# Order on VectorE in a gated recurrence: xh times sine ahead of the scaled cosine, and the carry behind the low halves

### What is the reference?

```python
xh = x @ w_in + b_in                       # x: layer-normed rows, xh: 1024 wide
gate_x = sigmoid(bdl(xh, w_gx, b_gx))      # block-diagonal, 8 blocks
gate_a = sigmoid(bdl(xh, w_ga, b_ga))
log_a = -8.0 * gate_a * softplus(a_real_param)
a = exp(complex(log_a, a_imag_param * gate_a))
xc = complex(xh[..., :512], xh[..., 512:]) * gate_x * sqrt(max(1 - exp(2 * log_a), 1e-6))
h = scan(h[s] = a[s] * h[s - 1] + xc[s])   # along each sequence
y = concat(h.real, h.imag) @ w_out + b_out
x1 = x + layernorm(y)
```

### What was edited?

Two orders on VectorE change. The product of xh with the scaled sine comes ahead of the product that forms the scaled cosine, which waits for ScalarE's cosine. The carry is taken after the low halves of the transposed rows, not ahead of them.

```diff
@@ rotate_products(t)
                 dve.tensor_tensor(turns[:], gain[:], sin[:], ALU.mult).then_inc(gsin_done, 1)
-                dve.wait_ge(cos_done, t + 1)
-                dve.tensor_tensor(frac[:], gain[:], cos[:], ALU.mult).then_inc(gcos_done, 1)
                 dve.wait_ge(gsin_done, t + 1)
                 wait(dve, h_done, 2 * t)
                 dve.tensor_tensor(halves(cross), halves(xh), both(turns), ALU.mult).then_inc(cross_done, 1)
+                dve.wait_ge(cos_done, t + 1)
+                dve.tensor_tensor(frac[:], gain[:], cos[:], ALU.mult).then_inc(gcos_done, 1)
                 dve.wait_ge(gcos_done, t + 1)
                 dve.wait_ge(cross_done, t + 1)
                 dve.tensor_tensor(halves(xh), halves(xh), both(frac), ALU.mult).then_inc(fwd_mul_done, 1)
@@ recur(t)
                 dve.tensor_tensor(h[:, 1], h[:, 1], cross[:, 0], ALU.add).then_inc(h_done, 1)
+
+            def keep_last(t):
+
                 dve.wait_ge(h_done, 2 * (t + 1))
                 at = slice(t + 1, t + 2) if isinstance(t, int) else bass.ds(t + 1, 1)
                 dve.tensor_scalar(carry[:], h[:, :, :, T - 1], keep[:, at], None, ALU.mult).then_inc(carry_done, 1)
@@ step(t)
                     recur(t)
                 if not (isinstance(t, int) and t >= NT - 2):
                     xt_low(t + 2, range(G))
+                if not last(t):
+                    keep_last(t)
                 if isinstance(t, int) and t == NT - 2:
                     ffn_statistics()
```

### What did one profiled run look like?

The page is one execution under the profiler, slowest core; times in us unless marked ns, Lnnn a source line. Parts: engine busy times, 40 slices in busy tenths (PEclk is TensorE's granted clock), DMA queues, the critical chain, the costliest instruction groups (busy, mean ns, idle before and its releaser), DMA issues.

```text
span 2820.7 us, 29480 instructions
## 1 busy us (share of the span) xinstructions
PE 2752.7 (98%) x11136; PEld 2056.1 (73%) x11136; DVE 1456.3 (52%) x1546; ACT 1302.5 (46%) x2017; POOL 243.0 (9%) x446
## 2 busy tenths in 40 slices
PE   6899999999999899999999999999999999999998
PEld 4466555666555458888888888888888888888887
DVE  6999999999999963332232222222322223233222
ACT  7878888888887632331331322322223223133122
POOL 0100001100001100010010100100100001001000
PEclk9999999999999899999999999999999999999999
DMA  3011111112110241100100100100010010011000
GB/s 128 15 45 67 67 45 45 45 59 74 45 45 30 84 133 38 60 31 1 53 20 19 49 12 31 45 16 31 26 35 31 1 60 30 1 56 34 1 15 16
DMA packets 57856, 115.43 MB, mean 41 GB/s; under 512 B 3947, under 2 KB 4081, under 8 KB 57493
## 3 DMA queue, kind: packets, MB, share of 16 engines
q1 hardware_dynamic: 57748, 113.96, 11.6%
HBM read 80.40 MB, written 33.55 MB: 40 GB/s over the span
## 4 chain that ended last, share of the span: by engine, by line
PE 63%; DVE 0%; DMA 0%; POOL 0%; ACT 0%; issue 0%; POOLq 0%; DVEq 0%; ACTq 0%
PE psum L1248 12%; PE psum L1250 12%; PE psum L1249 12%; PE psum L1302 8%; PE psum L1300 8%; PE psum L1301 8%; PE psum L1242 1%; PE psum L1299 0%; DMA stage<-in_sw 0%; DVE sw_lo L1450 0%; DVE rows L1498 0%; DVE w_lo L1450 0%; POOL y_sc L1192 0%; ACT sw_hi L1354 0%; ACT psum L1399 0%
## 5 line engine op out<-in xcount | busy, mean ns | idle before, releaser
L1466 DVE TENSOR_TENSOR hid_lo<-psum,hid_hi 128x512 fp32r<-128x512 f32 x256 | 177.0, 691 | 553.6 <-ACT hid_hi L1388 553.5
L1459 DVE SCALAR_TENSOR_TENSOR psum<-psum,b_s,xn 128x512 f32<-128x512 f32 x128 | 97.2, 759 | 689.1 <-PE psum L1250 687.7
L489 PE MATMUL psum<-wout,h 128*128 128x512 f32 x960 | 422.2, 595 | 5.5 <-DVE xt_lo L740 5.5
L1248 PE MATMUL psum<-xt_hi,sw_hi 128*128 128x512 f32 x1024 | 398.5, 389 | 0.2 <-DVE sw_lo L1450 0.2
L1250 PE MATMUL psum<-xt_hi,sw_lo 128*128 128x512 f32 x1024 | 398.3, 389 | 0.0
L1249 PE MATMUL psum<-xt_lo,sw_hi 128*128 128x512 f32 x1024 | 398.3, 389 | 0.0
L489 PEld LDWEIGHTS psum<-wout,h 128*128 128x128 f32 x960 | 181.7, 190 | 229.1 <-issue 219.7
L1388 ACT ACTIVATE hid_hi<-psum 128x512 fp32r<-128x512 f32 x256 | 153.2, 598 | 363.6 <-DVE psum L1459 359.6
L1362 ACT ACTIVATE xn<-psum,b_s 128x512 f32<-128x512 f32 x128 | 88.3, 690 | 460.3 <-PE psum L1250 460.3
L463 PE MATMUL psum<-xt_hi,w_hi 128*128 128x512 f32 x512 | 234.0, 457 | 13.1 <-DVE xt_lo L740 9.9
L1371 ACT ACTIVATE psum<-psum,b_r 128x512 f32<-128x512 f32 x128 | 84.5, 660 | 317.3 <-PE psum L1250 316.0
(11 more groups left out here) (172 smaller groups left out, 4685.7 us busy)
## 6 DMA issues: line engine op xcount, KB each, us to landing
rows<-in_x SPq DMA_DIRECT2D x32, 1024.0 KB, 5.7
stage<-in_w SPq DMA_DIRECT2D x72, 256.0 KB, 3.3
x_rows<-rows SPq DMA_DIRECT2D x16, 1024.0 KB, 4.3
rows<-x_rows SPq DMA_DIRECT2D x16, 1024.0 KB, 5.6
out_rows<-rows SPq DMA_DIRECT2D x16, 1024.0 KB, 4.2
stage<-in_sw SPq DMA_DIRECT2D x24, 256.0 KB, 3.4
h<-in_w_in SPq DMA_DIRECT2D x1, 2048.0 KB, 10.4
wout<-in_w_out SPq DMA_DIRECT2D x1, 2048.0 KB, 12.4
```

Of the source, the lines that this page charges most:

```text
L489: mm = pe.matmul(bank, h[:, k // KC, k % KC, j * P:(j + 1) * P], wout[:, k], start=(k == 0 and not bias_first), stop=(k == HC - 1 and bias ...
L1248: pe.matmul(bank, w_hi[:, kc, at], xt_hi[:, kc], start=(kc == 0), stop=False)
L1466: dve.tensor_tensor(hid_lo[:, k % 2], bank, hid_hi[:, k % 2].bitcast(F32), ALU.subtract).then_inc(hid_lo_done, 1)
```

### How fast was the old version?

| | |
|---|---|
| median of three runs | 2823.57 us (2822.76 to 2823.81) |
| profiled execution | 2822.48 us, span 2820.7 us |
| TensorE (PE) matmul, busy | 2752.7 us, 98% of the span |
| VectorE (DVE), busy | 1456.3 us, 52% |
| ScalarE (ACT), busy | 1302.5 us, 46% |
| GpSimd (POOL), busy | 243.0 us, 9% |
| mean granted TensorE clock | 0.991 of full speed |

### Did it help?

Run time stayed within half a per cent, down by 0.31%.

The changed kernel takes 2814.59 us (median of eight runs, 2814.08 to 2814.72) against 2823.16 us for the kernel before beside it: ratio 0.9969, 95% interval 0.9959 to 0.9978. The profiled execution took 2814.67 us with a span of 2812.9 us.

What follows compares the result with a forecast made beforehand. The prediction took TensorE as the bound, 59.89 us busy of a 59.90 us tile, with VectorE nearly full at 57.62 us. Terms 1.8 + 1.5 + 1.0 + 0.8 = 5.1 us won gave 2818.5 us, range 2815.5 to 2822.5.

Steps and rivals of the forecast that it cites:

- only the waits can be won: Where the change acts: only TensorE's waits for VectorE at a tile's end can be won; nothing is removed, only reordered.
- the 2.89 us wait for the low halves: After the first tile, ahead of the output projection: sine product covers 1.48 us, carry's move 0.3 us; about 1.8 us goes.
- Waits in the loop: TensorE's 0.28 us wait for low halves, once in two tiles, estimated six times, vanishes: 1.5 us.
- The wait behind the loop: After the last loop tile, TensorE's 1.04 us wait goes; VectorE gains about 1.8 us there if the cosine is as late.
- The step that failed: Last tile: transposes ahead of the output product hang on TensorE and GpSimd, so no more than 0.84 us goes.
- the wait for h: Last tile: TensorE's 0.84 us wait for h, the most that can go there, entered as 0.8 us.
- The way in which the time would have come out slower: Last tile: shifted gaps keep the 0.83 granted clock low twice as long, 10 us more against 5 won: 2828.5 us; slower 0.06.

### Why the change won more than forecast

The forecast was 2818.5 us, 5.1 us won; 8.6 us were. The main cause is as foreseen: TensorE works nearly without a pause and only loses where VectorE ends a tile late, and the product of xh with the sine fills the time in which VectorE stood for the cosine. With that order alone and the carry left in place the kernel takes 2814.87 us; with the carry's move alone 2821.67 us, which is not clear of no difference. The size was not foreseen: of the 3.5 us won beyond the forecast, 1.49 us are time at the lower clock behind a wait, which the forecast put at nothing with its words that only the waits can be won, and 1.2 us come at the last tile, where it set a bound of 0.84 us and 2.02 us went. VectorE does not set the pace of each tile: in the loop 1.70 us went in eleven tiles, 0.15 us in each, although VectorE's wait for the cosine alone, gone now, was 0.34 us in such a tile.

The terms of the forecast, one by one, by starts of TensorE's products in the two traces:

- First tile, the 2.89 us wait for the low halves cut by 1.8 us: 1.79 us. Right: VectorE began the low halves 1.78 us earlier, counted from TensorE's first projection of the next tile. That no wait was left was not foreseen: TensorE came 1.01 us later to this point. Of that, 0.81 us lie ahead of the first gate product, as GpSimd's two small operations that make the scales of the rows took 5.89 us with the new order of VectorE's products and 5.10 us with the old one.
- Waits in the loop, six of 0.28 us, put at 1.5 us: 1.70 us. Right (the six waits before were 1.6 us in all). Here each part of the change suffices (652.10 us with the products' order alone, 652.05 us with the carry's move alone, 651.97 us with both, 653.67 us before), so it isn't the carry that is needed for it.
- The wait behind the loop, 1.0 us: 1.11 us. Right, and the products' order did it: with the carry's move alone the wait stays at 1.05 us. It counts only because the last two tiles got faster too: with the old order of the products in those two alone the wait is gone, and they take 106.11 us and not the 105.00 us of the kernel before.
- **The missing term: the clock behind the wait after the first tile, 1.49 us.** Before, TensorE stood 2.89 us and then ran at a granted clock of 0.61 and 0.53 in the two windows from 108 to 112 us, near the lower of its levels, 1.2 GHz; sixteen products took 8.63 us and not 7.13 us. The forecast counted a wait as what it lasts. With the first tile alone put back to the old order the kernel takes 3.2 us more than the changed one: 1.8 us of wait and 1.4 us in the tile behind it (60.72 us instead of 59.30 us). The Trainium skill, "TensorE: Matmul & The Clock Gate" (Part 1: The HAM clock gate), states that the throttled clock is the default and that activity releases it. The granted clock in the trace before, down behind the wait and at 1.00 again from 112 us on, with products running, agrees.
- **The step that failed: at the last tile no more than 0.84 us goes, because the transposes ahead of its output product hang on TensorE and GpSimd.** 2.02 us went. They do hang on GpSimd, but two of GpSimd's small operations ended 0.06 us behind two of VectorE's sums of 2.3 us, one taking 2.12 us and not the 0.19 us that it takes when no sum meets it. So GpSimd's chain moved with VectorE, which had won the cosine's wait of 1.47 us in each of the last two tiles, and the last transposes came 1.00 us earlier beyond the shift of all that stands ahead. The rest is the wait for h, 0.84 us, gone as forecast (1.03 us by starts). With the old order in the last two tiles alone the kernel takes 3.0 us more than the changed one, and the 2.12 us operation and the 0.84 us wait are both back. That VectorE's sums held GpSimd is read from the ends, which agree within 0.06 us in the traces; no run took the sums away. The Trainium skill, "SBUF — State Buffer" (Who interferes with whom), states that a VectorE instruction with two SBUF inputs contends with a GpSimd instruction that reads SBUF, and that the port pair they share is an exclusive lock. The two sums have two such inputs, and the trace agrees (2.12 against 0.19 us).
- The last output product's stretch came 0.51 us shorter, also not forecast. It goes with when the clock rises in it: over six traces of kernels that share this code it takes from 29.27 to 32.09 us, so 0.51 us is within that spread and not shown to be the change's.
- The way in which the time would have come out slower, a low clock at the last tile lasting twice as long, did not happen: between 945 and 1020 us the mean granted clock is 0.86 before and 0.89 after.

The sum by the trace is 1.79 + 1.49 + 1.70 + 1.11 + 2.02 + 0.51 = 8.62 us, with a start of the program that happened to be 0.82 us longer in that execution.

### What carries over to other kernels?

Where the bound engine waits, price the wait with what follows it: look at the granted clock in the windows behind it, since the products there may run at half speed (here sixteen took 8.63 us and not 7.13 us). When one engine seems to set a bound, check whether its long instructions are long by themselves, by their length elsewhere in the trace: here small GpSimd operations whose ends coincided with the ends of VectorE's instructions moved with VectorE. Two edits that go after the same wait do not add up (in the loop 1.57 us and 1.62 us alone, 1.70 us together); made one by one they show which of them is needed. And a wait that is removed counts only as far as later waits for the same engine do not take the time back: here 1.11 us was lost again where the last two tiles kept the old order.

### What did the runs show of the hardware that was not expected?

The granted clock fell behind single waits of 2.60, 2.89 and 2.94 us ahead of the output projection and cost the tile behind them 1.4 to 1.6 us (60.72 to 60.93 us against 59.3 us); behind waits of 0.38 and 0.41 us at the same place it stayed at 1.00. A GpSimd operation on 128x4 numbers took 0.19 or 2.12 us with operands of the same size, the longer time when it ended 0.05 to 0.06 us behind a VectorE sum with two inputs. That the sum held it is read from these ends and not from a run without the sum.
